# A hint on the loop branches of five engines, and one weighting placed in front of TensorE's branch on the flag

**Profiler page.** One profiled execution on the slowest core, in us unless ns is written; L12 is line 12 of the kernel. 1 busy time (PEld: TensorE's weight loads), 2 busy tenths in 40 slices (PEclk: granted clock), 3 DMA queues, 4 the chain that ended last, 5 costly groups with the idle time before them and its releaser, 6 DMA issues.

```text
span 4141.0 us, 78186 instructions
## 1 busy us (share of the span) xinstructions
PE 3957.9 (96%) x25984; PEld 2144.0 (52%) x25984; DVE 1871.2 (45%) x5500; ACT 2512.1 (61%) x3297; POOL 494.8 (12%) x357
## 2 busy tenths in 40 slices
PE   5999999999999999999999999999999999999996
PEld 3455555555554555555555545555545555545543
DVE  3354444444444444445444444544444444444433
ACT  0666666665666665666656566656566655666672
POOL 1111011111011110111110111110111101111100
PEclk6999999999999999999999999999999999999996
DMA  3322323232323232322223232323232223232220
GB/s 81 63 65 59 63 58 67 56 70 54 68 51 74 56 70 54 69 50 68 62 55 63 54 70 56 73 52 67 52 73 56 67 57 67 52 72 58 50 44 13
DMA packets 153753, 249.45 MB, mean 60 GB/s; under 512 B 24891, under 2 KB 127593, under 8 KB 153205
## 3 DMA queue, kind: packets, MB, share of 16 engines
q1 hardware_dynamic: 153204, 242.51, 27.9%
HBM read 163.01 MB, written 80.65 MB: 59 GB/s over the span
## 4 chain that ended last, share of the span: by engine, by line
PE 94%; issue 2%; ACT 2%; DVE 1%; SPq 0%; DMA 0%; POOL 0%; POOLq 0%; DVEq 0%; ACTq 0%
PE ps_o L500 27%; PE ps_s L484 27%; PE ps_a L380 8%; PE ps_a L399 7%; PE ps_c L425 4%; PE ps_a L383 4%; PE ps_a L413 3%; PE ps_c L438 2%; PE ps_c L471 2%; PE ps_c L458 2%; PE ps_c L432 2%; PE ps_a L392 1%; ACT probs L574 1%; PE ps_c L448 1%; PE ps_c L442 1%
## 5 line engine op out<-in xcount | busy, mean ns | idle before, releaser
L574 ACT ACTIVATE probs<-ps_s 115x808 f32<-115x808 f32 (+1 forms) x2688 | 2202.2, 842 | 1303.8 <-PE ps_s L484 1300.6
L484 PE MATMUL ps_s<-Qs,Ks 98*115 98x404 bf16 (+1 forms) x5376 | 1400.9, 356 | 93.5 <-issue 74.3
L500 PE MATMUL ps_o<-probs,v 115*17 115x404 f32 (+1 forms) x10752 | 1231.2, 528 | 0.9 <-ACT probs L574 0.9
L484 PEld LDWEIGHTS ps_s<-Qs,Ks 98*115 98x115 bf16 (+1 forms) x5376 | 606.5, 135 | 900.6 <-issue 551.5
L500 PEld LDWEIGHTS ps_o<-probs,v 115*17 115x17 f32 (+1 forms) x10752 | 181.4, 96 | 433.2 <-issue 413.2
L380 PE MATMUL ps_a<-w_conv_sb,xa_sb 128*108 128x192 f32 (+1 forms) x1792 | 360.4, 347 | 26.8 <-DVE h L697 18.4
L380 PEld LDWEIGHTS ps_a<-w_conv_sb,xa_sb 128*108 128x108 f32 (+1 forms) x1792 | 305.0, 181 | 104.0 <-DVE h L697 62.3
L399 PE MATMUL ps_a<-xnT,w_qk_sb 96*128 96x404 f32 x768 | 314.0, 532 | 4.5 <-ACT f L591 3.5
L1035 POOL TENSOR_TENSOR parts<-r,const 128x808 bf16<-128x808 f32 x96 | 168.6, 1756 | 1180.2 <-DVE r L715 1180.2
L711 DVE CAST parts<-f 128x404 bf16<-128x404 f32 x192 | 99.6, 519 | 428.8 <-ACT f L591 428.8
L1024 POOL TENSOR_TENSOR ve<-mv,const 117x7 f32<-117x7 f32 x32 | 6.7, 208 | 2104.2 <-DVE mv L767 2104.2
(11 more groups left out here) (119 smaller groups left out, 3405.4 us busy)
## 6 DMA issues: line engine op xcount, KB each, us to landing
scr_parts<-parts SPq DMA_DIRECT2D x96, 606.0 KB, 3.0
Qs<-scr_parts SPq DMA_DIRECT2D x576, 101.0 KB, 3.8
Ks<-scr_parts SPq DMA_DIRECT2D x576, 101.0 KB, 4.9
xa_sb<-in_x SPq DMA_DIRECT2D x32, 756.0 KB, 4.8
out<-y SPq DMA_DIRECT2D x32, 486.0 KB
xb_sb<-in_x SPq DMA_DIRECT2D x64, 189.0 KB, 5.1
out<-y SPq DMA_DIRECT2D x32, 60.8 KB
scr_shift<-in_no_shift SPq DMA_DIRECT2D x32, 37.9 KB, 2.2
```

The costliest lines, as they stand in the source:

```text
L484: last = mm(ps_s[0:rows(tile), n % 2, hf, 0:HF], Ks[:, (half + g) % 2, j, TS * tile:TS * tile + rows(tile)], Qs[:, (half + g) % 2, j, hf * ...
L500: last = mm(ps_o[32 * j:32 * j + HD + 1, hf, 0:HF], v[0:m, half, tile, 4 * g + j], probs[0:m, (half + unit) % 2, j, hf * HF:hf * HF + HF], ...
L574: nc.scalar.activation(probs[0:m, (half + unit) % 2, j].rearrange("p (a n) -> p a n", a=2), ps_s[0:m, n % 2, :, 0:HF], ACT.Exp).then_inc(s ...
```

**Starting point.**

- time, median of 3 runs: 4133.36 us (4129.53 to 4142.29)
- span of the profiled execution: 4141.0 us
- TensorE (PE) busy: 3957.9 us, 96%
- ScalarE (ACT) busy: 2512.1 us, 61%
- VectorE (DVE) busy: 1871.2 us, 45%
- GpSimd (POOL) busy: 494.8 us, 12%
- chain that ended last: PE / issue / ACT: 94% / 2% / 2%
- mean granted TensorE clock over the span: 0.948

**Reference program.**

```python
h = tok(x, w, b, cls_token, pos_embedding)           # 16x16 patches, stride 8, 768 -> 192
h = concatenate([h, txt], axis=1)                     # (32, 806, 192)
h = h + attn(layernorm(h), ...)
h = h + ffn(layernorm(h), ...)
return h

# attn, per head
attn = softmax(q @ k.T * hd ** -0.5)
out = (attn @ v) -> concatenate heads -> @ proj_w.T + proj_b
# ffn
logits = l2norm(X) . l2norm(slot_params) * scale
D = softmax(logits, over tokens);  C = softmax(logits, over slots)
Y = C . (W_up . gelu(W_down . (D.T @ Xn) + b_down) + b_up)
```

**Modification.** The loop of each of the five engines is opened by another call, for that engine alone, with `hint_back_edge=True`. It makes a branch hint the first instruction of every iteration and attaches it to the branch that closes the loop. On PE, the two halves of the weighting of unit 19, the last but one, no longer stand in quarters 77 and 78. They stand at the end of quarter 79, behind the fill of that quarter, so that they are the last matmuls in front of the branch on the flag at quarter 80. The matmuls themselves are the same.

```diff
@@ sync @@
-            with sp.Fori(0, (B - 2) // 2 - 1) as j:
+            with nc.Fori(0, (B - 2) // 2 - 1, engines=[mybir.EngineType.SP], hint_back_edge=True) as j:
                 step(2 * j + 1, True, True, True, 1)
                 step(2 * j + 2, True, True, True, 0)
@@ tensor @@
                     if prep and unit + 1 == UNITS:
                         scores(i + 1, 0, j, 1 - parity)
-                    if att and j in (1, 2):
+                    if att and j in (1, 2) and unit != UNITS - 2:
                         weigh(i, unit, parity, j - 1)
                     if q in FILLS:
...
                         elif fin:
                             finish(i - 1, FILLS[q])
+                    if att and q == 4 * (UNITS - 1) - 1:
+
+                        weigh(i, unit, parity, 0)
+                        weigh(i, unit, parity, 1)
...
-            with pe.Fori(0, (B - 2) // 2) as j:
+            with nc.Fori(0, (B - 2) // 2, engines=[mybir.EngineType.PE], hint_back_edge=True) as j:
@@ scalar @@
-            with act.Fori(0, (B - 2) // 2) as j:
+            with nc.Fori(0, (B - 2) // 2, engines=[mybir.EngineType.Activation], hint_back_edge=True) as j:
@@ vector @@
-            with dve.Fori(0, (B - 2) // 2) as j:
+            with nc.Fori(0, (B - 2) // 2, engines=[mybir.EngineType.DVE], hint_back_edge=True) as j:
@@ gpsimd @@
-            with pool.Fori(0, (B - 2) // 2) as j:
+            with nc.Fori(0, (B - 2) // 2, engines=[mybir.EngineType.Pool], hint_back_edge=True) as j:
```

**Forecast.** The prediction took TensorE to bound the kernel, losing time to idle gaps at branches and half clock behind them. Its terms, 75 + 26 + 55 - 15 = 141 us saved, gave 3992 us, range 3915 to 4110 us.

**After the run.** New time over old: 1.0215, so slower.

The kernel became slower. The four timed runs after the change took 4225.09 us in the median (4208.92 to 4237.88), those of the kernel before 4131.44 us (4128.07 to 4142.29). The ratio is 1.0215 with a 95% interval of 1.0177 to 1.0254. The prediction was 3992 us, in a range of 3915 to 4110 us. The profiled execution after has a span of 4207.1 us, 66.1 us above that of the kernel before.

What follows compares the result with a forecast made beforehand.

Steps and rivals of the forecast that it cites:

- The hint removes the gap at 14 taken loop branches and the slow stretch behind it: At TensorE's loop branch: the hint saves the 2.04 us gap and 3.3 us of slow clock, 14 times, 75 us.
- At the flag the move lays 1.74 us of ready work over the branch: At the odd step's flag branch: two weighting halves of 0.87 us cover the branch, 15 times, saving 26 us.
- Half of the remaining lost clock of the flags: TensorE's slow clock: of 110 us still lost after the loop-branch saving, half is counted as regained, 55 us.
- ScalarE's pace in quarters 76 to 79 and VectorE's division: Scores without weighting between them, and the division in front of the projection: about 0.5 us each, a cost of 15 us.
- The way to the slower side: Loop branch keeps its gap, shifted code stalls the even flag branch: 120 us more, 4255 us; chance of slower 0.09.

**Why the prediction was wrong.**

**The main cause of the measured outcome is a branch to which the forecast's sum gave no cost: the flag branch of the even step became long.** It was cheap in the kernel before: 1.05 to 1.70 us on PE's sequencer, nearly hidden under 1.5 us of queued matmuls. It jumps over the long branch of the maxima, and a fetch of a block of code had started 0.6 to 1.3 us ahead of it. In all eight traces the branches end 2.3 to 2.9 us after the nearest fetch starts; by that distance the head start is what made it cheap. With the weighting moved, the last instructions in front of the branch are 32 short ones, which the sequencer passes in 1.03 us (1969.87 to 1970.90 us in its records). By the author's estimate from the times of the fetches the new block begins within them; no record gives the slot. The fetch starts 0.9 to 1.6 us behind the branch instead. The branch then takes 3.37 to 4.11 us and leaves a gap of some 3.3 us. The sum of gaps at the even flags went from 6.4 to 50.5 us, while those at the loop branches fell from 33.0 to 7.6 us.

What shows it: with the weighting moved as in the change, and no hints, the kernel took 4202.4 us (ratio 1.0157, 1.0115 to 1.0199). With the same move and PE's loop placed some 22 slots further in its block, by the same estimate with the block's beginning ahead of the weighting, the fetch started 0.5 to 0.7 us ahead of the branch and the kernel took 4147.18 us (ratio 1.0020, 0.9988 to 1.0052); the even flag branch was back to 1.72 to 2.28 us. With nothing moved and the loop some 80 slots further, the even flag branch was long (3.34 to 3.87 us) and the kernel took 4163.08 us (ratio 1.0053, 1.0024 to 1.0081). The weighting moved in the even steps alone cost time (4170.92 us, ratio 1.0083, 1.0047 to 1.0119), in the odd steps alone none that was measured (4142.4 us, ratio 0.9988, 0.9954 to 1.0021).

The price is in good part one of clock and not of idle time. Between the moved weighting alone and the same with the loop placed further, the profiled spans differ by 40.6 us (4192.5 and 4151.9), and 35.1 us of that is PE's busy time (3967.2 and 3932.1); its waits for ScalarE and without a releaser together differ by 6.4 us. The mean granted clock of the timed runs was 0.945 in the median for the first and 0.956 for the second. In the measured change itself, the piece between the even flag and the loop branch took 7.3 us for 5.0 us, 15 x 2.3 = 35 us of the 66 us between the two spans. In it the trace before loses nothing to the lower clock in any of the 15 iterations, the trace after 22.2 us in sum (what the granted clock lacks of its full level, times the length). The other 31 us lie mostly in the long pieces between the branches, where single traces of nearly the same code differ by as much (133 us of lost clock in the kernel before, 106 us with the hints alone); they are not assigned.

Step by step:

- *The hint removes the gap at 14 taken loop branches and the slow stretch behind it, 75 us.* This failed, and it is the largest term of the forecast's 141 us. The loop branch took 3.65 us in the median with the hint and 3.66 us without it, and the hints alone gave 4132.22 us, ratio 0.9988 (0.9966 to 1.0009). The forecast took it without a reason that a hint that is given is a fetch made ahead. PE fetched no fewer blocks, 299 in both traces. Why the hint had no effect was not tested, nor whether the two flag branches in the body bear on it.
- *At the flag the move lays 1.74 us of ready work over the branch and leaves a gap of 1.1 us, 26 us in sum.* This failed too. The odd gap grew from 2.56 to 3.26 us in the median. Before the change the branch already had work over it: the matmuls of the last scores and of the fill were queued when it started. At the start of an odd flag branch 12 matmuls and weight loads had not begun in either kernel. Before, they lasted 1.55 us. Now they are the end of the weighting, and last 0.91 us, and the gap grew by about that difference. What was placed last here replaced the cover and did not add to it (0.91 us for 1.55 us).
- *Half of the remaining lost clock of the flags, 55 us, comes back.* It did not: the gaps at the flags grew (39.0 to 48.6 us and 6.4 to 50.5 us in sum), and the mean clock over the span went from 0.948 to 0.940. The stake was also sized too high: the pieces from the odd flags to the even ones held 78 us of lost clock in the kernel before, not 110 us.
- *ScalarE's pace in quarters 76 to 79 and VectorE's division cost 15 us.* The direction was right: the waits for ScalarE's exponential rose by 7.5 us. No new wait for the division appeared (7.2 us, once, in both).
- *The way to the slower side was a hint that does not survive, an even flag branch that stalls, and 4255 us.* The hint had no effect and the even flag branch did stall, and the time came out 30 us below; the loop branch kept its length, but its gaps shrank from 33.0 to 7.6 us in sum. But the reason given for the stall, shifted code, was not the right one: the move leaves the number of instructions in front of the branch as it was, the hint shifts them by one, and the hints alone left the branch at 1.35 to 1.69 us. What did change is when the fetch starts against the branch: 0.6 to 1.3 us ahead before, 0.9 to 1.6 us behind after. The 9% given to this side was too little: the even flag branch could be seen to cost PE 0.56 us in a trace where its twin cost 2.87 us, and that difference had no explanation when the forecast was made.

**What to carry to other kernels.**

In this kernel the length of a branch over a long stretch of code went with the start of the nearest fetch (it ended 2.3 to 2.9 us after it). That start changed with the place of the loop in memory (from 0.6 to 1.3 us ahead of the even flag branch to 1.0 to 1.5 us behind it) and with the instructions right in front of the branch (to 0.9 to 1.6 us behind it). Two copies of the same branch took 1.5 and 3.6 us, and with short instructions moved in front of the cheap one it took 3.7 us. Ask of each cheap branch why it is cheap before code near it is moved, and look at the sequencer's records of the branches, with the instruction fetches beside them. Ask also what already lies queued where work is to be placed as cover: at these flags 12 matmuls and weight loads were queued in either kernel, and the gap went with how long they ran, 1.55 us before and 0.91 us after. Longer matmuls in the last place were not tried. And count the clock beside the gaps: with the move at its better place PE stood idle some 36 us longer in the profile than in the kernel before (219.8 and 183.1 us, the span less PE's busy time), and the ratio of the times was 1.0020 (0.9988 to 1.0052).

**What the runs showed of the hardware that was not expected.**

- The end of a branch kept its distance from the start of a fetch. All 352 branches counted (44 in each of eight traces) ended 2.3 to 2.9 us after the nearest fetch started. With the fetch 0.6 to 1.3 us ahead the even flag branch of the kernel before took 1.05 to 1.70 us; with it 0.5 to 0.7 us ahead 1.72 to 2.28 us; with it 0.1 us behind 2.76 us, in one step; with it 0.9 to 1.6 us behind 3.3 to 4.1 us.
- With the moved weighting alone the fetch started 0.6 us ahead of the even flag branch in 3 steps and 0.9 to 1.6 us behind it in 12, with the same code and with the weight loads of the weighting at the same times before the branch to within 3 ns. Nothing lay between the two in that trace. What decides it is not shown.
- Moving the head of a loop within its block, with the loop's instructions and their order kept, moved the time by 0.5% in one kernel (1.0053, 1.0024 to 1.0081) and took the ratio from 1.0157 to 1.0020 in another.
- An idle gap of PE of some 3.1 us behind the even flag was followed by half the clock within the same 5 us (0.62 granted in 1976 to 1980 us). Behind a gap of 1.38 us the clock stayed at its full level (1.00 granted in the two stretches of 4 us around it); that was in the kernel with the move and the loop placed some 22 slots further.
- The branch hint on PE left both its branch (3.66 and 3.65 us) and its count of fetches (299) as they were, while on the other instruction queue the packets fell from 250 to 222.
